# Two of the transposes of h and one addition of bo change places in an attention block kernel

### Which function is being tuned?

```python
h = jnp.maximum(_layernorm(x, axis=-1), 0.0)
q = heads(h @ Wq + bq)
k = heads(h @ Wk + bk)
v = heads(h @ Wv + bv)
scores = jnp.einsum('bhqd,bhkd->bhqk', q, k) * scale
scores = jnp.where(mask[:, None] == 0, -jnp.inf, scores)
attn = jax.nn.softmax(scores, axis=-1)
out = jnp.einsum('bhqk,bhkd->bhqd', attn, v)
out = out.transpose(0, 2, 1, 3).reshape(b, s, D_MODEL)
x = x + out @ Wo + bo
```

### Which lines change?

The turn of h's first tile (slot 1) writes psO in place of a bank of the ring, and leaves the ring; it waits for the readers of psO, and the first value products of the block wait for the turn's readers. The turn of the second tile goes from slot 5 to slot 6, where it stands behind the value products and the c turn; ScalarE reads it at slot 7. GpSimd adds bo to the second y tile at slot 3 of the next block in place of slot 63. In block 0 and in the last block's tail some of this stays as it was.

```diff
-TURNS = {1: [("h", 0, 0)], 5: [("h", 1, 0)], 6: [("c", 1, -1)], 10: [("h", 2, 0)], 13: [("h", 3, 0)],
+TURNS = {1: [("h", 0, 0)], 6: [("c", 1, -1), ("h", 1, 0)], 10: [("h", 2, 0)], 13: [("h", 3, 0)],
...
-    RING += [("s", _u)] + [x for x in TURNS.get(_u, ()) if x[0] == "h"]
+    RING += [("s", _u)] + [x for x in TURNS.get(_u, ()) if x[0] == "h" and x[1] > 0]
...
+            if item[:2] == ("h", 0):
+                return psO[:]
...
-                    if u == (54 if k - 1 == LAST else 63): add_bo(k - 1, 1)
+                    if u == 54 and k - 1 == LAST: add_bo(LAST, 1)
+                    if u == 3 and k - 2 != LAST: add_bo(k - 2, 1)
...
+            def relu(k, n):
+
+                act.wait_ge(h_turned, due(4 * k + n + 1))
+                if n == 0:
+                    act.wait_ge(qkv_done, due(12 * k))
+                nc.scalar.activation(hT_hi[:, :, P * n:P * n + P], bank1(k, ("h", n, 0)).rearrange("p (t q) -> p t q", q=P),
+                                     ACT.Relu).then_inc(h_hi_done, 1)
...
+                    if u == 7 and k > 0 and have(k):
+                        relu(k, 1)
...
-                        if kind == "h" and have(k):
-                            act.wait_ge(h_turned, due(4 * k + n + 1))
-                            if n == 0:
-                                act.wait_ge(qkv_done, due(12 * k))
-                            nc.scalar.activation(hT_hi[:, :, P * n:P * n + P], bank1(k, (kind, n, rel)).rearrange("p (t q) -> p t q", q=P),
-                                                 ACT.Relu).then_inc(h_hi_done, 1)
+                        if kind == "h" and have(k) and u != 6:
+                            relu(k, n)
...
-                    wait_bank1(k, (kind, n, rel))
+                    if n == 0 and k > 0:
+                        pe.wait_ge(o_hi_done, 4 * (k - 1))
+                        pe.wait_ge(o_lo_done, 4 * (k - 1))
+                    else:
+                        wait_bank1(k, (kind, n, rel))
...
+                        if n == 0 and have(k):
+                            pe.wait_ge(h_hi_done, 4 * k + 1)
+                            pe.wait_ge(h_lo_done, 4 * k + 1)
```

### Where does the old version spend its time?

The page is one execution under the profiler, slowest core; times in us unless marked ns, Lnnn a source line. Parts: engine busy times, 40 slices in busy tenths (PEclk is TensorE's granted clock), DMA queues, the critical chain, the costliest instruction groups (busy, mean ns, idle before and its releaser), DMA issues.

```text
span 1587.3 us, 27500 instructions
## 1 busy us (share of the span) xinstructions
PE 1547.2 (97%) x7489; PEld 1040.7 (66%) x7489; DVE 1442.1 (91%) x3505; ACT 1418.9 (89%) x3433; POOL 752.6 (47%) x674
## 2 busy tenths in 40 slices
PE   7899999999999999999999999999999999999987
PEld 6566666666666666666666666676676666666644
DVE  7889899999999989999998999999899999998976
ACT  4899898998989899898998989999899999989884
POOL 3244455454454554455354354454445455353442
PEclk9899999999999999999999999999999999999988
DMA  7544444434444344444434444344444534444320
GB/s 230 124 110 104 129 111 108 137 95 139 101 129 119 101 139 103 130 111 114 132 97 131 101 131 117 93 144 105 125 113 103 143 93 139 101 114 111 99 73 27
DMA packets 154064, 183.63 MB, mean 116 GB/s; under 512 B 67748, under 2 KB 69808, under 8 KB 153904
## 3 DMA queue, kind: packets, MB, share of 16 engines
q1 hardware_dynamic: 149024, 179.76, 42.2%
q10 hardware_dynamic: 4888, 2.11, 0.6%
HBM read 54.79 MB, written 16.78 MB: 45 GB/s over the span
## 4 chain that ended last, share of the span: by engine, by line
PE 56%; DVE 16%; ACT 12%; SPq 7%; issue 7%; DMA 1%; ACTq 1%; DVEq 0%; POOL 0%
PE psP L858 24%; PE psO L950 10%; PE ps L920 10%; PE ps L932 9%; ACT ps L530 6%; DVE ps L688 6%; SPq L283 4%; ACT probs L586 4%; DVE probs L702 3%; SPq L324 2%; DVE neg_max L688 1%; DVE oT_lo L722 1%; ACTq L492 1%; DVE stats L613 1%; DVE probs L705 1%
## 5 line engine op out<-in xcount | busy, mean ns | idle before, releaser
L444 POOL TENSOR_TENSOR probs<-probs,keep_k 128x512 int32<-128x512 int32 x438 | 573.5, 1333 | 559.1 <-ACT probs L586 558.7
L688 DVE CUSTOM_DVE_ANT_0 ps<-ps,bias_q 128x512 f32<-128x512 f32 x1024 | 704.1, 694 | 100.4 <-PE ps L920 94.1
L530 ACT ACTIVATE ps<-ps,neg_max 128x512 f32<-128x512 f32 x1024 | 691.7, 675 | 66.4 <-DVE neg_max L688 49.0
L586 ACT ACTIVATE probs<-ps 128x512 f32<-128x512 f32 x1024 | 622.6, 609 | 52.4 <-PE psO L950 28.0
L920 PE MATMUL ps<-k_stack,q_stack 96*128 96x512 f32 x1024 | 431.5, 422 | 18.7 <-ACT ps L530 13.5
L932 PE MATMUL ps<-q_stack,k_stack 98*128 98x512 f32 x1024 | 421.1, 412 | 5.3 <-ACT probs L586 4.1
L702 DVE SCALAR_TENSOR_TENSOR probs<-turned,probs 128x512 f32<-128x512 bf16 x512 | 371.3, 726 | 5.4 <-ACT probs L586 4.5
L920 PEld LDWEIGHTS ps<-k_stack,q_stack 96*128 96x128 f32 x1024 | 194.8, 190 | 133.6 <-ACT ps L530 53.7
L950 PE MATMUL psO<-probs,v_sb 128*32 128x512 f32 x2048 | 251.7, 609 | 1.2 <-issue 1.2
L932 PEld LDWEIGHTS ps<-q_stack,k_stack 98*128 98x128 f32 x1024 | 196.9, 192 | 72.9 <-ACT probs L586 41.4
L530 ACT ACTIVATION_READ_ACCUMULATOR ps<-ps,neg_max 128x1 f32 x1024 | 223.0, 218 | 0.0
(11 more groups left out here) (87 smaller groups left out, 1891.9 us busy)
## 6 DMA issues: line engine op xcount, KB each, us to landing
k_stack<-oT_hi SPq DMA_DIRECT2D x380, 64.0 KB, 2.0
q_stack<-y_tile SPq DMA_DIRECT2D x360, 64.0 KB, 2.0
x_tile<-in_x_dram SPq DMA_DIRECT2D x66, 256.0 KB, 3.1
y_tile<-in_x_dram SPq DMA_DIRECT2D x62, 256.0 KB, 2.9
out_dram<-y_tile SPq DMA_DIRECT2D x62, 256.0 KB, 2.0
turned<-in_adj_dram SPq DMA_DIRECT2D x61, 256.0 KB, 3.0
q_stack<-part_hi SPq DMA_DIRECT2D x240, 64.0 KB, 2.0
k_stack<-oT_lo SPq DMA_DIRECT2D x196, 64.0 KB, 2.0
```

Source lines behind the costliest of these rows:

```text
L444: nc.gpsimd.tensor_tensor(bits, bits, keep_k[:, kt // 2, :], ALU.mult).then_inc(gpsimd_masked, 1)
L530: nc.scalar.activation(item, item, ACT.Exp, scale=-1.0, bias=neg_max[:, g % 2, col:col + 1], accum_out=exp_sum[:, col:col + 1]).then_inc(e ...
L586: nc.scalar.activation(probs[:, (SLOTS * b + n) % P_RING, :], ps2[:, n % 2, :], ACT.Exp, scale=SCALE).then_inc(exp2_done, 1)
L688: nc.vector.tensor_tensor_reduce(bank1(k, ("s", u)), bank1(k, ("s", u)), bias_q[:, qt, :], -SCALE, 3.0e38, ALU.add, ALU.min, neg_max[:, g ...
```

### How fast was the old version?

| | before |
|---|---|
| median of three runs | 1587.12 us |
| the profiled execution, its own time | 1589.11 us |
| its span | 1587.3 us |
| TensorE (PE) busy | 1547.2 us (97%) |
| VectorE (DVE) busy | 1442.1 us (91%) |
| ScalarE (ACT) busy | 1418.9 us (89%) |
| GpSimd (POOL) busy | 752.6 us (47%) |
| VectorE mask L702, mean of one | 726 ns |
| VectorE score reduction L688, mean of one | 694 ns |
| ScalarE first exponential L530, mean of one | 675 ns |
| ScalarE second exponential L586, mean of one | 609 ns |

### Did it help?

Run time stayed within half a per cent, down by 0.41%.

The changed kernel takes 1578.38 us (median of 6 runs, 1575.05 to 1580.84), against 1585.33 us for the kernel before in as many runs (1582.15 to 1588.4). The ratio is 0.9959 with a 95% interval of 0.9948 to 0.9971: some 6.5 us less, with an interval of 4.6 to 8.2 us.

A forecast was written before the change was run, and what follows sets the result against it. The prediction took TensorE to bound the steady stretches. It set 11 us won from slot 62 to 6 against 3 us given back by the second turn: 1587 - 8 = 1579 us, with a range of 1569 to 1589 us.

The forecast's parts named there:

- the gain of 11 us: Slot 62 to 6: TensorE's lost time won back, taken as 0.75 us for each of 15 blocks.
- The bound: Steady stretches: TensorE busy for all 11.4 us of eight slots without turns; 0.85 us lost from slot 62 to 6.
- The cause of the loss: Behind the first turn: bo's addition delays VectorE's mask (1.80 us against 0.73), then exponential and scores, 0.85 us late.
- What is given back: Slot 6: second turn behind the 1.9 us of value products, a longer stretch without new scores; 0.2 us a block, 3 us.
- The other side: Slots 6 and 3: turns starve VectorE and ScalarE 0.6 us a block, bo blocks another mask; 1596 us; slower 0.16.
- The cap: Whole kernel: TensorE's weight loads before scores wait only 53.7 us for exponentials, capping what a better turn order wins.

### Why was the prediction right in time and wrong in its main step?

The forecast of 1579 us, with faster as the likeliest case, met the 1578.38 us. What it was built from held in part, and that the two numbers meet is in part luck: the gain of 11 us that it put on TensorE's lost time from slot 62 to 6 came out as 10.2 us in the trace, and the 3 us given back as 3.8, but neither mainly for the reason that it gave.

- **The bound.** It said that TensorE bounds the kernel and that 0.85 us is lost per block between slots 62 and 6. TensorE it was: a plain stretch of eight slots keeps it busy for all of its 11.4 us. But the 0.85 us was read from one block, and that one was among the four of 15 in which VectorE's mask is delayed by the addition of bo, so that the stretch takes 13.2 to 13.4 us. In ten others the stretch takes 12.8 us, and removing the loss brought 0.5 us a block (12.79 to 12.27 us), not 0.75. The size was off by a third; what brings the total near 11 us all the same is the four blocks in which the delayed mask cost 0.5 us more. The price of a turn, put at 0.6 us, is 0.43 us.
- **The cause of the loss, the step that failed.** It said that the loss has one place: GpSimd's addition of bo delays VectorE's mask (1.80 us for 0.73), the mask delays the exponential, and that delays the scores of slot 3; the bank that the first turn takes came in only as what ties the scores to that exponential. With bo moved alone the kernel took 1584.62 us, ratio 1.0001 (0.9988 to 1.0014). The gap of 0.68 to 0.70 us stands in each of 14 blocks without that collision, with a mask of 0.68 to 0.84 us. **The main cause of the gain is the ring:** the first turn takes one of the three PSUM banks that the first-pass scores share, so the scores of slot 3 must wait until the exponential of a tile one place nearer has freed its bank. With the first turn alone put into psO, the bank of the value products, idle then, they start 7.31 us, not 7.74, after the value products of slot 62, beside an unmoved exponential, and the kernel took 1577.68 us, ratio 0.9951 (0.9934 to 0.9968). That is all of the gain.
- **What is given back.** It said that the second turn, behind the value products, starves VectorE and ScalarE and costs 0.2 us a block, 3 us. The trace gives 3.8 us, but 2.5 of it in block 1, the one block of the changed kernel in which a mask on GpSimd comes ahead of VectorE's. Forcing the other order, with both turns moved and bo at slot 63, took that block's stretch from 15.0 to 13.8 us; the rest of the 2.5 us stays open. Another part, seen in one block: at slot 9 the scores take the bank of that turn and now wait for VectorE's low part of h (836.92 + 0.67 = 837.59, scores at 837.74, some 0.1 us late, as the products before them start 0.23 to 0.24 us apart, the last at 837.39):

```profile
836.92 0.67 DVE L662 SCALAR_TENSOR_TENSOR hT_lo<-ps,hT_hi 128x512 fp32r<-128x512 f32 x1
...
837.74 0.47 PE L933 MATMUL ps<-k_stack,q_stack 96*128 96x512 f32 x1
```

- **The other side.** It named, at 1596 us, the second turn costing in full and the moved addition of bo blocking another mask at slot 3. Both happened, one of them unnoticed in the time. With the second turn moved alone the kernel took 1593.26 us, 8 us more than before. And bo does block the mask of slot 3 in the changed kernel (a mask of 0.69 us takes 1.66):

```profile
830.24 1.28 POOL L429 TENSOR_TENSOR y_tile<-y_tile,bo_row 128x512 f32<-128x512 f32 x1
```
```profile
830.40 1.66 DVE L714 SCALAR_TENSOR_TENSOR probs<-keep_k,probs 128x512 f32<-128x512 int32 x1
```

  This costs nothing there: the stretch from 62 to 6 is 11.8 us in all ordinary blocks, whether that mask takes 0.9 or 1.8 us. The likely reason, which no run isolates, is that the value products of slot 6 follow and keep TensorE busy for 1.9 us while VectorE catches up.
- **What bo's move really does.** The second turn's new place brings GpSimd's first mask and a mask of VectorE to the same moment, 5.24 and 5.27 us after the start of slot 6's value products. When GpSimd wins, the stretch from slot 6 to 14 takes 14.2 us for 13.3 (with the second turn moved alone). With both turns moved and bo left at slot 63 the kernel took 1583.45 us; with VectorE's mask forced to go first by one wait, bo still at slot 63, 1578.03 us. So of the three parts one wins the time, one would lose it, and the third repairs the second by its timing. How bo's move tips the race is not isolated. The traces show that the good order goes with a late VectorE: with the second turn moved alone, the four blocks whose mask of slot 3 took 1.7 us were the four in the good order, and the ten in which it took 0.7 to 1.0 us were in the bad one. With both turns moved and bo at slot 63 this is less clean (one block with 0.9 us was good, one with 1.4 us bad), but three of the four bad blocks behind block 1 were just those in which bo at slot 63 had delayed a mask to 1.8 us and the mask of slot 3 then took 0.7 us.
- **The cap.** It took 53.7 us of weight loads' waits for exponentials as a cap. These fell only to 48.9 us while 7 us were won, since the trace booked the weight load's gap at slot 3 to a DMA in each of blocks 2 to 15. A cap taken from one releaser's sum can be too low.

### What carries over to other kernels?

Before a loss is put down to an event seen in one period, look for a period that has the loss without the event; here ten of 15 blocks had it, and one row of the next block already said so. In a ring of few buffers, a rare guest costs the steady users a place of lead each time: put it into a buffer that is idle then. And where two engines meet within some hundredths of a microsecond, make the order explicit with a wait on the engine that has slack; a move of unrelated work can win or lose the same time by chance, and an edit measured without its companions says little about its worth with them.

### What did the runs show of the hardware?

A collision of masks on VectorE and GpSimd is decided by who starts first, within some hundredths of a microsecond, and the second pays all of it: it takes 1.80 us for 0.69 (VectorE) or 1.82 for 1.29 (GpSimd) when the two start together. When it starts later it takes less by as much: a mask on VectorE 0.23 us behind GpSimd's took 1.60 us, one on GpSimd 0.36 us behind VectorE's 1.47. In the traces of before and after VectorE's mask ends 0.54 to 0.55 us behind the mask on GpSimd that won, and GpSimd's 1.12 to 1.17 us behind VectorE's, each some 0.14 us less than its own time. VectorE's score reduction, which reads one operand from PSUM, showed no such stretching: 664 of its 1024 in the kernel before ran beside an instruction of GpSimd, with a mean of 694 ns against 692 ns for the rest, and none took over 735 ns before or after. The Trainium skill, page "SBUF — State Buffer", section "Who interferes with whom", has the rule, that an instruction of VectorE with at most one SBUF input, outside the modes that use two ports, does not contend with GpSimd. The trace agrees in this.

That a kernel can be made 5 us faster by adding a wait (1583.45 to 1578.03 us), and that a late mask on VectorE goes with a shorter block, was not expected.
